# Splitting the memory-to-memory weight casts of a transformer layer into runs of at most 4096 bytes

### Which function is being tuned?

```python
def layer(x):                                   # x: 4 x 4096 x 1024, float32
    h = layernorm(x)
    q, k, v = (circulant(h, c, b) for c, b in (wq, wk, wv))   # 16 heads of 64
    attn = softmax(q @ k.T / 8) @ v
    x = x + circulant(attn, wo_c, wo_b)
    h = layernorm(x)
    scores = softmax(h @ gate_w.T)
    w, e = top_k(scores, 2); w = 2.5 * w / (w.sum() + 1e-20)
    y = sum(w[j] * (silu(h @ w_gate[e[j]]) * (h @ w_up[e[j]])) @ w_down[e[j]] for j in (0, 1))
    return x + y + (silu(h @ sw_gate) * (h @ sw_up)) @ sw_down
# w_gate, w_up: 8 x 1024 x 1408; w_down: 8 x 1408 x 1024; sw_*: 1024 x 2816 and back
```

### What was edited?

Each cast of weights from memory to memory is given `max_dma_last_dim=4096`, so that its runs are at most 4096 bytes. A row of the expert's pieces is 20 to 32 KB of float32, a row of a shared piece 8 KB (gate and up) or 22 KB (down). Data, order, queues and waits stay the same.

```diff
                 if k < len(GU_CUT):
-                    e.dma_start(out=wgu[k][rows], in_=wgu_f[k][rows]).then_inc(ex_cast, 16)
+                    e.dma_start(out=wgu[k][rows], in_=wgu_f[k][rows], max_dma_last_dim=4096).then_inc(ex_cast, 16)
                 else:
                     k -= len(GU_CUT)
-                    e.dma_start(out=wdn[k][rows], in_=wdn_f[k][rows]).then_inc(ex_cast, 16)
+                    e.dma_start(out=wdn[k][rows], in_=wdn_f[k][rows], max_dma_last_dim=4096).then_inc(ex_cast, 16)
@@
                 for k in range(4 * (p - 2), min(NFS, 4 * (p - 1))):
-                    e.dma_start(out=swgu[k], in_=swgu_f[k]).then_inc(sh_cast, 16)
+                    e.dma_start(out=swgu[k], in_=swgu_f[k], max_dma_last_dim=4096).then_inc(sh_cast, 16)
                 if p >= 4:
-                    e.dma_start(out=swdn[p - 4], in_=swdn_f[p - 4]).then_inc(sh_cast, 16)
+                    e.dma_start(out=swdn[p - 4], in_=swdn_f[p - 4], max_dma_last_dim=4096).then_inc(sh_cast, 16)
```

### What did one profiled run look like?

One profiled execution on the slowest core, in us unless ns is written; L12 is line 12 of the kernel. 1 busy time (PEld: TensorE's weight loads), 2 busy tenths in 40 slices (PEclk: granted clock), 3 DMA queues, 4 the chain that ended last, 5 costly groups with the idle time before them and its releaser, 6 DMA issues.

```text
span 2945.3 us, 57578 instructions; the slowest of 8 cores (2891.6 to 2945.3 us)
## 1 busy us (share of the span) xinstructions
PE 2325.3 (79%) x22232; PEld 1369.4 (46%) x22232; DVE 724.9 (25%) x1483; ACT 1404.4 (48%) x1454; POOL 363.4 (12%) x432
## 2 busy tenths in 40 slices
PE   5798889955846797856798749988999999999920
PEld 3554445532312353322354313543777777677710
DVE  6422223302211102211103201134122222222223
ACT  4555556675845796745699638941011111111100
POOL 2100000010100110100110101001122222222121
PEclk9899999987978898978899879989999999999965
DMA  9587887298799579699569798427588876694167
GB/s 237 123 151 136 154 159 155 113 241 168 161 125 181 139 173 158 149 128 187 135 176 145 178 133 203 125 66 253 188 294 275 302 258 227 211 331 176 58 220 251
DMA packets 116164, 533.30 MB, mean 181 GB/s; under 512 B 40528, under 2 KB 49760, under 8 KB 90464
## 3 DMA queue, kind: packets, MB, share of 16 engines
q0 software_dynamic: 64976, 276.90, 46.1%
q1 hardware_dynamic: 50928, 252.73, 27.3%
HBM read 574.80 MB, written 196.74 MB: 262 GB/s over the span
## 4 chain that ended last, share of the span: by engine, by line
PE 67%; another core or an unknown queue 9%; DMA 9%; DVE 5%; issue 4%; ACT 4%; SPq 0%; DVEq 0%; ACTq 0%; POOL 0%; POOLq 0%
PE psO L747 10%; PE psS L841 9%; PE psP L813 8%; PE psS L890 8%; PE psO L913 8%; PE psS L896 7%; PE psP L820 5%; PE psP L708 4%; PE psP L704 4%; DMA swg<-swgub 3%; ACT PT L970 3%; DMA out<-acc 3%; PE psP L700 2%; PE psP L793 2%
## 5 line engine op out<-in xcount | busy, mean ns | idle before, releaser
L970 ACT ACTIVATE PT<-psS,consts 128x1024 bf16<-128x1024 f32 x1024 | 1200.3, 1208 | 594.9 <-PE psS L841 543.6
L813 PE MATMUL psP<-xn2T,swg 128*128 128x512 bf16 x1408 | 397.5, 397 | 212.3 <-DMA swg<-swgub 198.7
L841 PE MATMUL psS<-QTp,KTp 64*128 64x512 bf16 x2048 | 417.4, 403 | 125.5 <-DMA QTp<-qd 72.6
L747 PE MATMUL psO<-Vp,PT 128*128 128x65 bf16 x8192 | 445.1, 198 | 32.3 <-issue 16.8
L747 PEld LDWEIGHTS psO<-Vp,PT 128*128 128x128 bf16 x8192 | 318.5, 100 | 283.3 <-issue 283.1
L987 ACT ACTIVATE egs<-psS 128x256 bf16<-128x256 f32 x253 | 94.6, 383 | 593.3 <-PE psS L890 581.6
L841 PEld LDWEIGHTS psS<-QTp,KTp 64*128 64x128 bf16 x2048 | 101.5, 93 | 450.5 <-issue 434.8
L890 PE MATMUL psS<-xeT,egu 128*128 128x256 bf16 x2024 | 263.9, 274 | 14.5 <-ACT egs L987 13.5
L896 PE MATMUL psS<-xeT,egu 128*128 128x256 bf16 x2024 | 263.5, 273 | 0.3 <-DVE eprod L1307 0.3
L813 PEld LDWEIGHTS psP<-xn2T,swg 128*128 128x128 bf16 x1408 | 114.1, 101 | 301.7 <-issue 240.3
L913 PE MATMUL psO<-edn,eprod 128*128 128x512 bf16 x1012 | 222.1, 379 | 3.5 <-DVE eprod L1307 1.2
(11 more groups left out here) (157 smaller groups left out, 1368.3 us busy)
## 6 DMA issues: line engine op xcount, KB each, us to landing
swg<-swgub SPq DMA_DIRECT2D x88, 512.0 KB, 16.9
xs<-zero SPq DMA_DIRECT2D x16, 2048.0 KB, 19.9
wgub<-wgu POOLq DMA_DIRECT2D x16, 2048.0 KB, 29.6
Vp<-vd SPq DMA_DIRECT2D x24, 1040.0 KB, 11.7
KTp<-kd SPq DMA_DIRECT2D x24, 1024.0 KB, 9.2
yd<-yst SPq DMA_DIRECT2D x46, 512.0 KB
swd<-swdnb SPq DMA_DIRECT2D x16, 1408.0 KB, 7.9
xst<-xf SPq DMA_DIRECT2D x8, 2048.0 KB, 14.2
```

Source lines behind the costliest of these rows:

```text
L747: ins = e.matmul(psO[:, 512 * h + 65 * qb:512 * h + 65 * qb + 65], PT[:, u % 4, 512 * h + 128 * qb:512 * h + 128 * qb + 128], Vp[n % 2][:, ...
L813: ins = e.matmul(ps[:], swg[(NFS * cc + a) % NSWG][:, 1 if kind == "up" else 0, k, :], xn2T[:, k, :], start=(k == 0), stop=(k == 7))
L841: ins = e.matmul(psS[u % 2][:, 512 * h:512 * h + 512], KTp[b][rows, kt * 128:(kt + 1) * 128], QTp[b][rows, qsl], start=True, stop=True, ti ...
L970: e.activation(PT[:, u % 4, :], psS[u % 2][:], AF.Exp, bias=C_M12, scale=C_EIGHTH).then_inc(ex, 1)
```

### How long did it take before?

| | us |
|---|---|
| median of 3 runs | 2965.19 |
| lowest, highest | 2950.27, 3141.69 |
| the profiled execution | 2946.86 |
| its span (slowest core) | 2945.3 |

### Did it help?

Faster: a run takes 5.2% less time than it did.

The changed kernel takes 2805.18 us (median of 4 runs, 2799.72 to 2973.5) against 2985.68 us for the kernel before (median of 4 runs). The ratio is 0.9478, with a 95% interval of 0.9408 to 0.9548: 5.2% faster. Both medians hold runs in which one die was disturbed; without them the kernel before takes 2957.7 us and the changed one 2801.1 us, and the ratio goes by these.

The account below looks back on a forecast made before the run. The prediction took TensorE to be held up by DMA loads behind long cast packets between about 600 and 1900 us. Its terms, 2965 - 271 - 30 + 80 = 2744 us, gave 2750 us, range 2640 to 2900 us.

Parts of the forecast that it names:

- the sum: Forecast arithmetic for the whole kernel: 2965 - 271 - 30 + 80 = 2744 us, given as 2750 us.
- If each run waits behind one packet, a load lands after 56 us: Shared-weight loads, 600 to 1900 us: eight runs per engine, each behind a cast packet near 49 KB, at most 7 us.
- The alternation: At the DMA engines, each 4 KB run of a shared load waits behind one cast packet, landing after up to 56 us.
- Most of the 271 us go: Attention with casts: TensorE's load stalls, 198.7 us for shared weights and 72.6 us for Q, K and V, mostly vanish.
- 20 to 50 us of slow matmuls come back: TensorE in the stalled stretch: stalls lower the clock to 0.71, so ending them regains 20 to 50 us, 30 summed.
- I take 80 us of the gain for dearer casts and delay: Cast queue: small packets make some 600 us of casts a third dearer, partly hidden, partly new delay; 80 us given back.
- the way to a slower kernel: Cast queue never drains, loads share saturated engines, expert stage waits for last casts: about 3040 us; slower by over 2%, 0.09.

### Why was the prediction right, and where its steps failed?

**The outcome.** The change was predicted to bring the kernel from 2965 us to 2750 us; it took 2805 us, 5.2% less than the kernel before (ratio 0.9478). The direction and the place (attention with the shared expert and the expert casts beside it) were right, and the gain was over-estimated: 221 us in the sum, against 153 us on the median core. That the time came so near owes something to luck, as the steps below show: one term came out near its size for another reason.

**The main cause.** Two queues share a core's 16 DMA engines: GpSimd's, with the memory-to-memory casts, and SyncE's, with the weights and the K, V and Q that TensorE waits for. Most of the casts ran in runs of 65536 bytes read, whose packet lasts 4.37 us, while a load's run of 4 KB lasts 0.20 us, so the casts had in effect the right of way: while TensorE stood idle for shared weights, the loads' queue had 17 to 27% of the engines, and TensorE idled 271.3 us for its loads on one core. With runs of 4096 bytes a cast's packet lasts 0.28 us, the loads had 34 to 43% in such stretches, and this idle fell to 51.4 us. The casts then end later in each chunk, where the engines had been half idle before (0.58 and 0.48 of DMA time from 1000 to 1100 and from 1800 to 1900 us in the kernel before). The three chunks of attention with casts became 144 us shorter, with DMA busy for 92 to 95% of them in place of 76 to 82%. That the stall is a matter of both queues wanting the engines at once, and not of packet length as such, was shown without the change: with the long runs kept and a cast released every 16 exponentials in place of every 13, the kernel took 2822.1 us (ratio 0.9581), and idle for shared weights fell to 71 to 104 us from 174 to 217 us.

**"If each run waits behind one packet, a load lands after 56 us."** The alternation was the right picture for short runs only, and the measure drawn from it was wrong. It makes the stall proportional to the packet. With packets of half the length (32768 bytes read, 2.07 us) the idle for shared weights stayed at 170 to 219 us, against 174 to 217 us, and the ratio of the times was 0.9955. The packet itself was also mis-sized: 32 KB written in 4.37 us, not 49 KB in up to 7 us, since the scatters had been taken for 1024 of the queue's packets, and the records hold 512 of 4096 bytes. What goes with the idle is the share of the engines that the loads had while TensorE waited for them: 17 to 27%, 20 to 25%, 31 to 33% and 34 to 43% for runs of 65536, 32768, 8192 and 4096 bytes, with idles of 174 to 217, 170 to 219, 113 to 133 and 15 to 43 us. With the two short sizes about one run of a load went by for one run of a cast (0.8 to 1.0), with the long ones 1.8 to 5.6; why the long runs let more by isn't shown. The Trainium skill, DMA: Bandwidth & Descriptors, section "Queues, rings and completion order", says that each engine goes round its queues and changes only at packet boundaries; the traces of the two short sizes agree, with shares of 31 to 43% near the 27 and 42% that equal turns would give. That page gives a packet of several descriptors as typical. The records here show single runs and no boundaries of turns, so how many runs made up one turn is not shown.

**"Most of the 271 us go."** 219.9 us went on that core. The sum took all of the 271 us, 51 us too much. What stays is 28.9 us for shared weights and 22.5 us for K, V and Q.

**"20 to 50 us of slow matmuls come back"** (30 us in the sum). This term was more than twice too large. The mean granted clock of that core rose from 0.905 to 0.928, but the busy time of TensorE fell only from 2325.3 us to 2312.9 us: 12 us. The slow clock stood mostly over time in which TensorE had nothing to do: the trace grants half the clock (1.2 GHz) for 562 us before and 400 us after, and TensorE was busy in 180 us and 145 us of them. The prediction named the clock of a window and didn't count the matmuls that ran in it.

**"I take 80 us of the gain for dearer casts and delay."** The size was near (66 us measured), by luck: the reason was another. Dearer casts: a third more was assumed; by the packet records all casts took 700 us of 16 engines before and some 740 us after, 6% more. The Trainium skill, DMA: Bandwidth & Descriptors, section "Rules for kernel authors", advises to join many small transfers into one large one, since below 64 KB one pays mostly overhead. No run here tests that: each cast stays one transfer of 0.5 to 2 MB written, and only its runs are short. The give-back came from order within one queue: the accumulating stores of the shared result stand behind the postponed casts, took a median of 74.3 us to land in the stretch at the end of the first such chunk, and kept four buffers full, so that TensorE idled 66.3 us (59.5 to 105.8 us over the cores). With four more buffers the kernel took 2756.6 us, some 40 us less. The prediction named a cast queue that doesn't drain only as the way to a slower kernel, with the expert stage waiting for it; the stores that share the queue were not looked at.

**The sum, once more.** 51 us too much from the load waits and 18 us too much from the clock, against 80 us taken where 66 us were measured: this makes a gain of some 166 us in place of 221 us, and 159 us were measured on that core (153 us on the median core).

**What limits it now.** With the new wait taken away, the DMA engines were at 1.01 of their time from 600 to 1400 us on the core read. This suggests that DMA itself is the next bound of the stage; it wasn't tested by taking DMA work away.

### What carries over to other kernels?

When bulk transfers and transfers that somebody waits for share the DMA engines, first add up the demand of both in the stretch where they meet. If it is over one, somebody waits, and the size of the bulk runs helps to decide who: here half the length (32768 bytes) brought under 0.5%, 8192 bytes 3.9% and 4096 bytes 5.2%, so one step down is not a test. Spreading the bulk transfers in time bought nearly the same here (4.2%) without touching a packet, and the two didn't add up. Then look at what stands behind the bulk work in its own queue, because that is where the postponed time comes out.

### What did the runs show of the hardware that was not expected?

- Casts from memory to memory hardly lose by small runs: 86 MB in runs of 2048 bytes written cost some 740 us of 16 engines, in runs of up to 32768 bytes 700 us, and 636 us in runs of up to 16384 (core 7; the records lengthen when the engines are shared, so a part of these differences can be that). Much of a run's time scales with its bytes: 4.37 us for 32768 written, 2.07 us for 16384, 0.53 us for 4096, 0.28 us for 2048.
- Over a factor of two in packet length (4.37 us and 2.07 us) the waiting loads noticed nothing (idle of 174 to 217 and 170 to 219 us), and over the next factor of seven (to 0.28 us) most of the wait went (15 to 43 us).
- While TensorE waited for shared weights, about one run of the loads' queue went by for each run of the casts' queue where casts wrote 2048 or 4096 bytes in a run (0.8 to 1.0), but 1.8 to 2.6 where they wrote 16384, and 2.9 to 5.6 where they wrote up to 32768.
- A rise of the mean granted clock from 0.905 to 0.928 went with 12 us less of TensorE's busy time out of 2325.3 us, on one core: of the 562 us at half clock before, TensorE was busy in 180 us.
